# The tail of a decoder layer in an explicit order: two attention steps, 32 gate/up products and the expert ranking

### Which function is being tuned?

```python
for each of 8 sequences of 128 tokens, width 128:
x = layernorm(x + self_attention(x))          # 16 heads of 64, causal, softmax
x = layernorm(x + cross_attention(x, ctx))    # 16 heads of 8, masked softmax, biases
then over all 1,024 tokens:
    logits = x @ router_w.T                   # 8 experts
    multiplier, selected = sparsemixer_eval(logits, 0.01)   # top 2, threshold, softmax gates
    for e in range(8):
        h = jax.nn.silu(x @ w_gate[e].T) * (x @ w_up[e].T)  # width 256
        out = out + dense_w[:, e:e + 1] * (h @ w_down[e].T)
x = layernorm(x + out)
```

### What does the change do?

The loops over the pipeline steps now end before step 7. The calls of steps 7, 8, 9 and 10 stand after them one by one, in an order written out for each engine, with the gate/up products, their silu and their `hidden` at new places and in new PSUM banks, T0 among them. All 32 products are in this list. One table, FREE, names for each call in it what must have released its bank. The ranking is cut into ten pieces, `rank_0` to `rank_9`, of two to four steps; a step now waits for itself at once, and `hidden` calls stand between the pieces. The arithmetic is the same.

```diff
@@ -68,20 +68,10 @@
-    GATE_PE = {(7, "turn_oc"): [0], (7, "turn_ccat"): [1], (7, "turn_x2"): [2], (7, "mix_c1"): [3], (7, "mix_c3"): [4, 5],
...
-    NFILL = 22
+    TAIL = B - 1
+    NFILL = 32
...
-        FILL_BANK = [Y0, Y1, Y0, X0, X1, Y1, T1, OS, X0, X1, Y0, Y1, OS, X0, X1, Y0, Y1, OS, X0, X1, Y0, Y1]
+        FILL_BANK = [Y0, Y1, X0, X1, Y1, T0, T1, OS, X0, X1, Y0, Y1, OS, T0, X1, X0,
+                     T1, T0, Y1, X1, T0, X0, T1, OS, Y1, Y0, X0, T1, T0, X1, OS, Y0]
...
-        GATE_FREE = {0: [(maxed["s"], LAST + 3)], 1: [(maxed["s"], LAST + 4)], 2: [(maxed["c"], LAST - 1)],
...
-        HELD = {(B - 2, 1): [0, 1], (B - 1, 0): [3, 4], (B - 1, 1): [2, 5], "turned": [6]}
+        FREE = {
...
+            ("gate_up", 8): [(maxed["c"], 29)],
...
+            ("gate_up", 15): [(hid_done, 9)],
...
+            ("gate_up", 30): [(hid_done, 24)],
...
+            ("gate_up", 31): [(hid_done, 26)],
...
@@ scalar engine @@
+            exp("c", 0, 7)
+            evac_ccatT(6)
+            exp("c", 1, 7)
+            exp("c", 2, 7)
+            evac_turned_c(0, 7)
+            gate(7)
+            evac_turned_c(1, 7)
+            exp("c", 3, 7)
+            gate(8)
+            evac_turned_c(2, 7)
+            gate(9)
+            evac_turned_c(3, 7)
+            gate(10)
+            gate(11)
+            gate(12)
+            gate(13)
+            gate(14)
+            gate(15)
+            evac_ccatT(7)
+            gate(16)
...
+            gate(28)
+            rank_exp()
+            gate(29)
+            gate(30)
+            gate(31)
...
@@ vector engine @@
+            def step(ins):
+                step.count += 1
+                ins.then_inc(r_step, 1)
+                dve.wait_ge(r_step, step.count)
+            step.count = 0
...
+            def rank_0():
+                dve.wait_ge(logit_evac, B)
+                step(dve.tensor_reduce(m1, s, AX_X, ALU.max))
+                step(tt(d1, s, wide(m1), ALU.subtract))
+                at_top(hot1, s, m1)
...
+            def rank_5():
+                step(tt(d2, s2, wide(z1), ALU.subtract))
+                dve.engine_nop().then_inc(r_exp_in, 1)
+                at_top(hot2, s2, z1)
+                step(tt(hot2, hot2, pos_e[:], ALU.mult))
+
+            def rank_6():
+                first_place(hot2)
+
+            def rank_7():
+                dve.wait_ge(r_exp, 1)
+                step(tt(e1, e1, keep1, ALU.mult))
+                step(tt(e2, e2, keep2, ALU.mult))
+                step(dve.tensor_reduce(z1, e1, AX_X, ALU.add))
...
+            evac_logits(7)
+            rank_0()
+            hidden(21)
+            rank_1()
+            hidden(22)
+            rank_2()
+            hidden(23)
+            rank_3()
+            rank_4()
+            hidden(24)
+            rank_5()
+            hidden(25)
+            hidden(26)
+            hidden(27)
+            rank_6()
+            hidden(28)
+            rank_7()
+            rank_8()
+            rank_9()
+            hidden(29)
+            hidden(30)
+            hidden(31)
 
             def combine(c, e):
...
-            def step(ins):
-                steps[0] += 1
-                ins.then_inc(r_step, 1)
-                two, third = (steps[0] - 1) // 3, (steps[0] - 1) % 3
-                if third < 2 and NFILL + 2 * two + third < 2 * KB:
-                    hidden(NFILL + 2 * two + third)
-                dve.wait_ge(r_step, steps[0])
...
@@ tensor engine @@
+                if not freed("gate_up", i):
+                    wait(pe, hid_done, hid_before(i))
...
+            score_c(7, 0)
+            gate_up(6)
+            turn_oc(6)
+            score_c(7, 1)
+            turn_ccat(6)
+            gate_up(7)
+            project_out_c(6)
+            turn_c(0, 7)
+            gate_up(8)
+            gate_up(9)
+            gate_up(10)
+            turn_c(1, 7)
+            turn_x2(6)
+            turn_c(2, 7)
+            route(6)
+            gate_up(11)
+            mix_c(0, 7)
+            mix_c(1, 7)
+            turn_c(3, 7)
+            gate_up(12)
+            mix_c(2, 7)
+            mix_c(3, 7)
+            gate_up(13)
+            gate_up(14)
+            turn_oc(7)
+            gate_up(15)
+            gate_up(16)
+            turn_ccat(7)
+            gate_up(17)
+            project_out_c(7)
+            gate_up(18)
+            gate_up(19)
+            gate_up(20)
+            turn_x2(7)
+            gate_up(21)
+            route(7)
+            gate_up(22)
+            gate_up(23)
+            gate_up(24)
+            gate_up(25)
+            gate_up(26)
+            gate_up(27)
+            gate_up(28)
+            gate_up(29)
+            gate_up(30)
+            gate_up(31)
 
             def down_product(c, e):
                 ce = c * E + e
                 pe.wait_ge(hid_done, (ce + 1) * FB)
...
-                if ce == 2:
-                    pe.wait_ge(oc_evac, B)
+                if ce < 3:
+                    pe.wait_ge(hid_done, hid_of(Y_BANK[ce]))
```

More of the change, by code:

```diff
@@ L201, in hid_before, with hid_of @@
             return max([j + 1 for j in range(i) if gate_bank(j) is gate_bank(i)], default=0)
+        def hid_of(b):
+            return max(j + 1 for j in range(NFILL) if FILL_BANK[j] is b)
         def on(b):
@@ L243, in build_decoder @@
-        HELD = {(B - 2, 1): [0, 1], (B - 1, 0): [3, 4], (B - 1, 1): [2, 5], "turned": [6]}
+        FREE = {
+            ("score_c", 0, 6): [(v_evac, 16), (maxed["s"], 30)],
+            ("gate_up", 2): [(maxed["c"], 25)],
+            ("score_c", 0, 7): [(hid_done, 3), (hid_done, 4)],
+            ("gate_up", 8): [(maxed["c"], 29)],
+            ("gate_up", 15): [(hid_done, 9)],
+            ("gate_up", 21): [(hid_done, 16)],
+            ("gate_up", 26): [(hid_done, 22)],
+            ("turn_s", 0, 7): [(turned_evac["c"], 23)],
+            ("turn_s", 2, 7): [(turned_evac["s"], 29)],
+            ("turn_c", 0, 6): [(turned_evac["s"], 31)],
+            ("turn_c", 2, 6): [(turned_evac["c"], 25)],
+            ("gate_up", 5): [(turned_evac["c"], 27)],
+            ("turn_c", 0, 7): [(hid_done, 6)],
+            ("turn_c", 2, 7): [(turned_evac["c"], 29)],
+            ("gate_up", 13): [(turned_evac["c"], 31)],
+            ("gate_up", 17): [(hid_done, 14)],
+            ("gate_up", 20): [(hid_done, 18)],
+            ("gate_up", 28): [(hid_done, 21)],
+            ("gate_up", 3): [(maxed["c"], 26)],
+            ("gate_up", 9): [(maxed["c"], 30)],
+            ("gate_up", 14): [(hid_done, 10)],
+            ("gate_up", 19): [(hid_done, 15)],
+            ("gate_up", 29): [(hid_done, 20)],
+            ("turn_s", 1, 7): [(turned_evac["c"], 24)],
+            ("turn_s", 3, 7): [(turned_evac["s"], 30)],
+            ("turn_c", 1, 6): [(turned_evac["s"], 32)],
+            ("turn_c", 3, 6): [(turned_evac["c"], 26)],
+            ("gate_up", 6): [(turned_evac["c"], 28)],
+            ("turn_c", 1, 7): [(hid_done, 7)],
+            ("turn_c", 3, 7): [(turned_evac["c"], 30)],
+            ("gate_up", 16): [(turned_evac["c"], 32)],
+            ("gate_up", 22): [(hid_done, 17)],
+            ("gate_up", 27): [(hid_done, 23)],
+            ("project_qc", 6): [(x1T_evac, 7)],
+            ("mix_s", 0, 7): [(cq_evac, 7)],
+            ("mix_s", 1, 7): [(cat_first, 8)],
+            ("project_out_s", 7): [(cat_last, 8)],
+            ("turn_x1", 7): [(res1_done, 8)],
+            ("project_qc", 7): [(x1T_evac, 8)],
+            ("gate_up", 7): [(cq_evac, 8)],
+            ("gate_up", 12): [(hid_done, 8)],
+            ("gate_up", 23): [(hid_done, 13)],
+            ("gate_up", 30): [(hid_done, 24)],
+            ("gate_up", 0): [(maxed["s"], 31)],
+            ("score_c", 1, 6): [(hid_done, 1), (hid_done, 2)],
+            ("score_c", 1, 7): [(maxed["c"], 27), (hid_done, 5)],
+            ("gate_up", 10): [(maxed["c"], 31)],
+            ("gate_up", 25): [(hid_done, 11)],
+            ("gate_up", 31): [(hid_done, 26)],
+            ("gate_up", 1): [(maxed["s"], 32)],
+            ("gate_up", 4): [(maxed["c"], 28)],
+            ("gate_up", 11): [(maxed["c"], 32)],
+            ("gate_up", 18): [(hid_done, 12)],
+            ("gate_up", 24): [(hid_done, 19)],
+            ("turn_oc", 5): [(oc_evac, 6)],
+            ("turn_ccat", 5): [(ccat_done, 6)],
+            ("project_out_c", 5): [(ccatT_evac, 6)],
+            ("turn_x2", 5): [(res2_done, 6)],
+            ("route", 5): [(x2T_evac, 6)],
+            ("mix_c", 0, 6): [(logit_evac, 6)],
+            ("turn_oc", 6): [(oc_evac, 7)],
+            ("turn_ccat", 6): [(ccat_done, 7)],
+            ("project_out_c", 6): [(ccatT_evac, 7)],
+            ("turn_x2", 6): [(res2_done, 7)],
+            ("route", 6): [(x2T_evac, 7)],
+            ("mix_c", 0, 7): [(logit_evac, 7)],
+            ("turn_oc", 7): [(oc_evac, 8)],
+            ("turn_ccat", 7): [(ccat_done, 8)],
+            ("project_out_c", 7): [(ccatT_evac, 8)],
+            ("turn_x2", 7): [(res2_done, 8)],
```

(265 more changed lines are left out.)

91 lines of the change are left out of this document (15 added, 76 removed).

### Where does the old version spend its time?

One profiled execution on the slowest core, in us unless ns is written; L12 is line 12 of the kernel. 1 busy time (PEld: TensorE's weight loads), 2 busy tenths in 40 slices (PEclk: granted clock), 3 DMA queues, 4 the chain that ended last, 5 costly groups with the idle time before them and its releaser, 6 DMA issues.

```text
span 258.9 us, 6792 instructions
## 1 busy us (share of the span) xinstructions
PE 242.2 (94%) x2242; PEld 209.6 (81%) x2242; DVE 191.3 (74%) x933; ACT 167.9 (65%) x558; POOL 92.7 (36%) x151
## 2 busy tenths in 40 slices
PE   6988999999999999999989998966989999999992
PEld 6977887887887887887857867845889999999992
DVE  2875778689589589689699696774467876675885
ACT  3678498988988988988979886438544833333000
POOL 3257947337338339439453360130011000010111
PEclk9999999999999999999999999997799999999998
DMA  6998000000000000000000000000000000000000
GB/s 202 365 366 327 6 0 4 0 4 1 3 1 3 0 4 1 3 0 4 4 0 3 1 0 4 0 4 0 3 0 0 3 1 4 0 23 0 22 23 20
DMA packets 6722, 9.09 MB, mean 35 GB/s; under 512 B 1056, under 2 KB 5280, under 8 KB 6304
## 3 DMA queue, kind: packets, MB, share of 16 engines
q1 hardware_dynamic: 4176, 7.09, 7.5%
q10 hardware_dynamic: 2512, 1.57, 2.2%
HBM read 8.14 MB, written 0.52 MB: 33 GB/s over the span
## 4 chain that ended last, share of the span: by engine, by line
PE 82%; DVE 8%; issue 3%; POOL 3%; ACT 2%; POOLq 0%; ACTq 0%; DVEq 0%
PE bank L1209 10%; PE bank L897 10%; PE bank L898 8%; PE bank L899 8%; PE bank L1045 6%; PE bank L988 6%; PE bank L1117 6%; PE bank L1061 6%; PE bank L1014 5%; PE bank L1030 4%; PE bank L1076 4%; PE bank L1135 2%; DVE probsT_s L628 1%; PE bank L928 1%; PE bank L927 1%
## 5 line engine op out<-in xcount | busy, mean ns | idle before, releaser
L313 POOL TENSOR_TENSOR probs_s<-probs_s,rec_sum_s 128x512 f32<-128x512 f32 x32 | 33.3, 1041 | 54.8 <-DVE rec_sum_s L622 54.7
L442 ACT ACTIVATE probs_s<-masked_s,nmax_s 128x128 f32<-128x128 f32 x128 | 49.8, 393 | 3.9 <-DVE nmax_s L614 3.5
L445 ACT ACTIVATE probs_c<-masked_c,nmax_c 128x128 f32<-128x128 f32 x128 | 40.3, 392 | 5.3 <-DVE nmax_c L614 5.3
L483 ACT ACTIVATE silu<-bank 128x256 f32<-128x256 f32 x54 | 20.5, 384 | 30.5 <-PE bank L899 30.5
L897 PE MATMUL bank<-ctx_hi,gu_hi 128*128 128x256 f32 x128 | 39.6, 310 | 0.0
L898 PE MATMUL bank<-ctx_lo,gu_hi 128*128 128x256 f32 x128 | 36.6, 286 | 0.0
L899 PE MATMUL bank<-ctx_hi,gu_lo 128*128 128x256 f32 x128 | 36.5, 285 | 0.0
L614 DVE CUSTOM_DVE_ANT_0 masked_s<-bank,causal 128x128 f32<-128x128 f32 x128 | 29.5, 286 | 4.1 <-PE bank L988 4.0
L614 DVE CUSTOM_DVE_ANT_0 masked_c<-bank,mask_add 128x128 f32<-128x128 f32 x128 | 28.9, 285 | 0.1
L897 PEld LDWEIGHTS bank<-ctx_hi,gu_hi 128*128 128x128 f32 x128 | 25.1, 196 | 1.5 <-issue 1.4
L898 PEld LDWEIGHTS bank<-ctx_lo,gu_hi 128*128 128x128 f32 x128 | 25.0, 196 | 0.0
(11 more groups left out here) (158 smaller groups left out, 595.7 us busy)
## 6 DMA issues: line engine op xcount, KB each, us to landing
raw<-in_gateT SPq DMA_DIRECT2D x1, 1024.0 KB, 9.4
raw<-in_upT SPq DMA_DIRECT2D x1, 1024.0 KB, 11.6
down_sb<-in_down SPq DMA_DIRECT2D x1, 1024.0 KB, 13.7
raw<-in_wvT SPq DMA_DIRECT2D x1, 512.0 KB, 5.9
ctxT_all<-in_ctxT SPq DMA_DIRECT2D x1, 512.0 KB, 7.2
masked_c<-in_mask ACTq DMA_DIRECT2D x1, 512.0 KB, 8.5
wo_sb<-in_woT SPq DMA_DIRECT2D x1, 512.0 KB, 8.2
x_tok<-in_x ACTq DMA_DIRECT2D x1, 512.0 KB, 17.6
```

The costliest lines, as they stand in the source:

```text
L313: pool.tensor_tensor(probs_s[:, g % 2], probs_s[:, g % 2], spread(rec_sum_s[:, 4 * g:4 * g + 4], 2, S), ALU.mult).then_inc(normed, 1)
L442: last = act.activation(probs_s[:, g % 2, i, :], masked_s[:, g % 2, i, :], ACT.Exp, scale=-1.0, bias=nmax_s[:, h:h + 1], accum_out=rsum_s[ ...
L445: last = act.activation(probs_c[:, g % 2, i, :], masked_c[:, g % 2, i, :], ACT.Exp, scale=-1.0, bias=nmax_c[:, h:h + 1])
```

### How long did it take before?

| what | before |
|---|---|
| median of 3 runs | 261.14 us |
| the profiled execution | 260.83 us, its span 258.9 us |
| TensorE (PE) busy | 242.2 us, 94% |
| VectorE (DVE) busy | 191.3 us, 74% |
| ScalarE (ACT) busy | 167.9 us, 65% |
| GpSimd (POOL) busy | 92.7 us, 36% |
| PE share of the chain that ended last | 82% |
| granted PE clock, mean of the span | 0.982 |

### What was predicted before the run?

The prediction took TensorE to bound the kernel. From 261.1 us it took off 5.5 (about 3 of idle time, 2.5 of clock) and added 2.5 for the ranking: about 258.0 us, range 253.5 to 262.0.

### Did it help?

The kernel now needs 2.7% less time.

The time fell from 261.03 us (4 runs of the kernel before) to 254.44 us, median of 4 runs (253.74 to 254.51). The ratio is 0.973, with a 95% interval of 0.968 to 0.978. I had forecast 258.0 us; the gain is 6.6 us where I expected 3.1.

What follows compares the result with a forecast made beforehand.

Steps and rivals of the forecast that it cites:

- PE as the bound, and its work unchanged: Whole kernel: TensorE, busy 94% of the span, bounds it; its work stays, so only idle time and clock move the time.
- The new order puts three gate/up products between the first two transposes: Last cross-attention, sequence 7: products of about 0.65 us each fill PE's waits of 1.38 and 1.97 us for the exponentials.
- About 3 us of idle time removed: Around the last cross-attention, 170 to 180 us: filling PE's pauses with gate/up products gains about 3 us.
- small waits may take back or give 0.5 us: New sequence of steps 7 and 8: small waits may change the time by 0.5 us either way.
- The clock, 2.5 us: PE's clock, 0.51 in 180 to 185 us after the pauses, should hold at 1.00, gaining about 2.5 us.
- The ranking, 2.5 us lost: After routing, PE has about 8 us of work, VectorE needs about 11 us to `hidden` 29; PE waits some 2.5 us.
- slower outcome: The fourth exponential and slow oc chain keep PE pausing, the clock falls, the ranking costs 2.5 us: 262.5 us.

### Why was the prediction wrong?

**The main cause.** TensorE (PE) waited less in the last attention steps, 0.9 us in place of 6.7, and its clock no longer fell, which was worth 2.4 us; the largest single piece is the place of one VectorE operation. The softmax of the last sequence's cross-attention runs in four groups: row maximum on VectorE, exponential on ScalarE, transposes on PE. In the old order `hidden` 7, the product of silu and up of gate/up product 7, stood on VectorE between the first and the second row maximum (maxima 0 and 1). So maximum 1 waited for exponential 0, for silu 7 behind it on ScalarE, and for `hidden` 7: it started at 174.27 us, though maximum 0 was done at 171.87. PE, with nothing else in its order, paused for 1.38 and 1.97 us, and its clock then fell to half. With this one `hidden` moved and all else as before, the kernel took 256.6 us instead of 260.9: 4.3 us. With `hidden` 6 and 7 and silu 7 moved early again in the new kernel, it took 257.0 us instead of 254.4; part of these 2.6 us is a wait of 0.72 us that silu 7 causes at its early place, so they do not measure `hidden` 7 alone. The 4.3 us are not a share of the 6.6 of the whole change: they hold the clock, which the new order keeps up even with the three operations early (mean 0.997). The Trainium skill, "TensorE: Matmul & The Clock Gate", section "Architectural detail: the array is 16× 32×32, not 1× 128×128", has ScalarE and VectorE as strict first-in-first-out queues. The trace agrees: VectorE sat idle for 1.61 us ahead of `hidden` 7 with the scores of maximum 1 already in PSUM.

**PE as the bound, and its work unchanged: right.** 2242 matmuls in both; the span moved by 3.9 us of idle and 3.0 us of busy time.

**"The new order puts three gate/up products between the first two transposes", as the reason why the pause goes: only part of the mechanism.** Moving two of these products alone, on the kernel before, took 259.2 us (median of 7): the wait of 1.97 us became one of 0.66 us, now for a bank that one of the held-up maxima frees, and by the mean clock of each execution the clock still fell in four of seven (259.2 to 260.1 us; the other three took 257.7 to 258.3). So the products do fill some of the pause, but it differed from one execution to the next whether the clock held. What they do not touch is the chain that makes the exponential late. I took the wait for the exponential as a given and looked only for something to put into it. The releaser named the exponential; one more question, what the exponential waited for, would have shown the idle 1.61 us on VectorE.

**"About 3 us of idle time removed" and "small waits may take back or give 0.5 us", two terms of the sum: mis-sized, and the step that failed.** Besides the two long waits, which add up to 3.3 us, PE had seven short ones of 0.2 to 0.8 us, 3.4 us in all. I took it that the new order would have as many of its own. It has two, of 0.7 and 0.2 us. So the waits of the attention steps fell by 5.8 us, and the stretch up to the last routing product became 9.2 us shorter where the sum had 5.5 (3 of idle time and 2.5 of clock).

**Idle time understates a pause.** PE's matmuls overlap, so the last one before a pause is shown as busy for 0.28 us where the next would start 0.12 us after it. PE's timeline of the kernel after, around the three pauses of the ranking:

```profile
192.13 0.28 PE L1131 MATMUL bank<-ctx_hi,gu_lo 128*128 128x256 f32 x1
192.65 0.39 PE L1129 MATMUL bank<-ctx_hi,gu_hi 128*128 128x256 f32 x1 [0.23 <-DVE qk_a L849]
192.87 0.28 PE L1130 MATMUL bank<-ctx_lo,gu_hi 128*128 128x256 f32 x1
...
193.34 0.28 PE L1131 MATMUL bank<-ctx_hi,gu_lo 128*128 128x256 f32 x1
194.24 1.13 PE L1513 MATMUL bank<-down_sb,raw 128*128 128x128 f32 x8 [0.62 <-DVE qk_a L849]
...
195.80 0.27 PE L1131 MATMUL bank<-ctx_hi,gu_lo 128*128 128x256 f32 x1
196.64 0.38 PE L1129 MATMUL bank<-ctx_hi,gu_hi 128*128 128x256 f32 x1 [0.57 <-DVE qk_a L849]
```

From start to start, less the usual 0.12 us, the pauses cost 0.40, 0.78 and 0.72 us, and the first matmul after two of them takes 0.1 us more: 2.1 us against 1.4 us in the idle column. With the old interleaving put back into the new kernel the time fell by 2.1 us, from 254.4 to 252.3. The two long pauses of the old order cost 1.54 and 2.13 us by this count and not 1.38 and 1.97, 0.16 us more each. If its seven short ones lose as much, the removal of seven waits in all is worth about 1.1 us beyond the idle column. This is an estimate; with 5.8 us of waits and 2.4 of clock it gives 9.3 us, against the 9.2 measured.

**The clock, 2.5 us: right, though the prediction shows no working for the size.** It counted 36 matmuls where 46 fit at full clock, in two windows with different kinds of matmuls. With the two pauses filled by transposes of no use, and every wait left as it was, the clock stayed at 1.00 and the time fell by 2.4 us, from 260.9 to 258.5. The Trainium skill, "TensorE: Matmul & The Clock Gate", section "A second HAM failure mode: psum-queue depth-cycling", tells of a kernel in which short pauses between groups of matmuls make the clock go to and fro between its two levels. The trace agrees as to short pauses: behind two of 1.38 and 1.97 us the granted clock was 0.51 from 180 to 185 us, the lower level of 1.2 GHz, and 1.00 again from 185 us on. It shows one fall and one return, and no repeated to and fro.

**The ranking, 2.5 us lost: right in mechanism and nearly in size.** The prediction named one wait, that of gate/up 33 for the bank that `hidden` 29 frees, and PE has it (0.57 us). Two waits ahead of it, of gate/up 31 for `hidden` 25 (0.23 us) and of the first down product for `hidden` 28 (0.62 us), were not named; they take from the same total. The ranking cost 2.1 us. The working was rougher than its result: 11 us less 8 us is 3 and not 2.5, and a gate/up product took 0.71 us where the prediction had 0.65, so that PE had 8.7 us of work and not 8, against the 10.9 us to the end of `hidden` 29. That the two slips nearly cancel is luck. Its slower outcome, in which PE keeps pausing, the clock falls and the ranking loses 2.5 us, was put at 262.5 us; its terms give 261.1 and 2.5, which is 263.6, and both figures lie above its own range.

**Not separated.** The new order without the new ranking gains 8.6 us (252.3 against 260.9 us), and moving `hidden` 7 alone gains 4.3. How the other 4.3 us divide is argued from the waits and not shown: they are the short waits and the pause of 1.4 us that the move leaves. For that pause the traces suggest a cause that no run tested. Before, the scores of group 0 started at 169.76 us, behind an output projection that had waited 0.68 us, and their transposes came 3.5 us later; the new order issues these scores ahead of that projection, at 165.34 us, and has two gate/up products, the second scores and the projection between them and their transposes, which come 4.6 us later without a wait. The place of two products ahead of the second transposes was shown to carry 1.2 us in the new kernel (255.6 us with them moved back), where they hide a wait for the bank that `hidden` 6 frees. The gains of the parts depend on the order in which they are made, and do not add up.

### What carries over to other kernels?

When the bounding engine waits, follow the wait one engine further: ask what its releaser waited for, and look in that engine's order for work that does not belong to the chain. A filler operation between two steps of a chain should need nothing that waits for the chain itself; here moving it brought 4.3 us, where moving two products into the pause brought 1.2 to 3.1. Count a pause of TensorE from start to start, count the short ones too, and put the clock that a long one costs on top.

### What did the runs show of the hardware?

- Transposes kept the clock up. With 12 and 18 transposes of the identity in the two pauses the granted clock was 1.00 from 170 to 190 us, where it had been 0.51 from 180 to 185. The Trainium skill, "TensorE: Matmul & The Clock Gate", section "Part 4: PE-mode transpose", says that transposes do not count as activity in the way other matmuls do. Here they did enough to hold the clock, and the measurement decides for this case. The profile lists them as matmuls and does not show in which mode they ran.
- One pause of 1.44 us ahead of the first transposes did not lower the clock (the kernel before with `hidden` 7 moved: 1.00 throughout the stretch), where pauses of 1.38 and 1.97 us with one gate/up product between them were followed by 0.81 and then 0.51. Nor do two such pauses settle it: with pauses of 1.45 and 0.66 us (two gate/up products moved) four executions of seven had a mean clock of 0.991 to 0.992 and three of 0.996 to 1.000, so the same order of work went either way.
- In the profiled execution of the kernel before the clock did not fall during the pauses: the last one ended at 176.56 us, and PE ran product 9 at a pitch of 0.12 us a matmul until 177.8, before the pitch went to 0.21 us from 178.9 on.
